# Cross-attention and a routed feed-forward on one core: another order for the first tiles, the ranks and the last norms, shorter roots on VectorE, end waits on SyncE

**Profiler page.** How to read it: one execution, slowest core, us unless ns; L and a number is a source line. 1 busy time by engine, 2 the same in 40 slices (tenths; PEclk the granted TensorE clock), 3 DMA queues, 4 the chain that set the end, 5 groups by cost and what they waited for, 6 DMA issues and landing times.

```text
span 443.8 us, 8803 instructions
## 1 busy us (share of the span) xinstructions
PE 376.3 (85%) x2809; PEld 267.1 (60%) x2809; DVE 276.5 (62%) x561; ACT 211.7 (48%) x335; POOL 151.4 (34%) x249
## 2 busy tenths in 40 slices
PE   3879999999783214689999999999999999999980
PEld 2345556665442112467777777777777777777760
DVE  4676575987969597559876455545554555454540
ACT  1266476877653895436654332433243333333320
POOL 7332040130400147422444434443344334432221
PEclk9999999999997555989999999999999999999996
DMA  8995011110112941111222222221232223222200
GB/s 287 426 423 212 1 48 49 47 50 1 47 49 83 387 194 37 37 16 33 38 37 44 38 48 39 43 33 34 49 49 29 46 43 49 32 42 32 25 3 0
DMA packets 17176, 35.26 MB, mean 79 GB/s; under 512 B 2832, under 2 KB 13328, under 8 KB 16112
## 3 DMA queue, kind: packets, MB, share of 16 engines
q1 hardware_dynamic: 9216, 24.74, 14.4%
q0 software_dynamic: 7488, 9.32, 13.1%
q10 hardware_dynamic: 432, 0.66, 0.4%
HBM read 26.31 MB, written 9.31 MB: 80 GB/s over the span
## 4 chain that ended last, share of the span: by engine, by line
PE 75%; DVE 12%; issue 5%; ACT 3%; DMA 2%; POOL 1%; ACTq 0%; POOLq 0%; DVEq 0%
PE psum L1369 31%; PE psum L1349 6%; PE psum L1385 5%; PE psum L1168 5%; PE psum L1386 5%; PE psum L1387 5%; PE psum L1180 3%; DVE gu L877 2%; PE psum L1153 2%; PE psum L1338 2%; PE psum L1209 2%; PE psum L1222 2%; PE psum L1234 2%; DMA region_a<-in_wv 1%; PE psum L1170 1%
## 5 line engine op out<-in xcount | busy, mean ns | idle before, releaser
L1369 PE MATMUL psum<-gu,region_b 128*128 x936 | 148.0, 315 | 2.5 <-DVE region_b L926 2.5
L1369 PEld LDWEIGHTS psum<-gu,region_b 128*128 128x128 f16 x936 | 92.0, 98 | 48.7 <-issue 3.1
L547 POOL DMA_INDIRECT out<-xn,s_idx x39 | 61.8, 1585 | 145.4 <-DVE xn L1061 136.4
L768 ACT ACTIVATE region_b<-psum 128x768 f16<-128x768 f32 x39 | 31.6, 810 | 78.2 <-PE psum L1349 78.2
L1048 DVE SCALAR_TENSOR_TENSOR region_b<-psum,uinv_tile,region_b 128x352 f32<-128x352 f32 x78 | 45.2, 583 | 35.3 <-PE psum L1369 35.0
L1385 PE MATMUL psum<-region_a,region_b 128*128 x195 | 53.9, 276 | 6.7 <-DVE slot_map L1086 4.5
L1067 DVE TENSOR_TENSOR region_b<-psum,region_b 128x640 f16<-128x640 f32 x39 | 32.1, 823 | 36.2 <-ACT region_b L768 36.2
L1387 PE MATMUL psum<-region_a,region_b 128*128 x195 | 53.9, 276 | 0.0
L1386 PE MATMUL psum<-region_a,region_b 128*128 x195 | 53.9, 276 | 0.0
L760 ACT ACTIVATE region_b<-psum,inv_tile 128x352 f32<-128x352 f32 x78 | 42.8, 553 | 18.9 <-PE psum L1369 16.0
L538 POOL DMA_INDIRECT region_b<-z_rows,g_idx x39 | 42.7, 1094 | 15.7 <-issue 11.5
(11 more groups left out here) (205 smaller groups left out, 557.0 us busy)
## 6 DMA issues: line engine op xcount, KB each, us to landing
gu<-in_w_gu SPq DMA_DIRECT2D x8, 1408.0 KB, 20.2
region_a<-in_w_dn SPq DMA_DIRECT2D x8, 768.0 KB, 9.5
region_b<-in_x SPq DMA_DIRECT2D x4, 512.0 KB, 6.6
out<-region_b SPq DMA_DIRECT2D x4, 512.0 KB, 3.2
z_rows<-z_s SPq DMA_DIRECT2D x4, 512.0 KB, 3.0
region_b<-z_rows,g_idx POOLq DMA_INDIRECT x39, 2.9
out<-xn,s_idx POOLq DMA_INDIRECT x39, 3.8
region_a<-in_wk ACTq DMA_DIRECT2D x1, 256.0 KB, 2.7
```

The lines of the kernel that those rows point to most:

```text
L547: pool.indirect_dma_start(out=out, out_offset=bass.IndirectOffsetOnAxis(ap=s_idx[:, t:t + 1], axis=0), in_=y_out[:, t % 2], in_offset=None ...
L1369: last = pe.matmul(pg[:, c, 0:CW], z[:, k], gu[:, bass.ds(e, 1), part, k, c * CW:(c + 1) * CW] .rearrange("p o n -> p (o n)"), start=(k == ...
```

**Starting point.**

| | us |
|---|---|
| median of 3 runs (lowest to highest) | 445.93 (445.7 to 447.13) |
| the profiled execution | 445.52 |
| its span in the trace | 443.8 |
| TensorE busy | 376.3 (85%) |
| VectorE busy | 276.5 (62%) |
| ScalarE busy | 211.7 (48%) |
| GpSimd busy | 151.4 (34%) |
| share of TensorE in the chain that ended last | 75% |

**Reference program.**

```python
x = x + xattn(layernorm(x), ctx, ctx, wq, wk, wv, wo, mask)
xf = layernorm(x).reshape(-1, 256)
probs = softmax(xf @ w_router.T)                 # 8 experts
topw, topi = top_k(probs, 2)
topw = topw / sum(topw)
combine = einsum('tk,tke->te', topw, onehot(topi))
gate = silu(einsum('th,eih->eti', xf, w_gate))   # inner width 704
up = einsum('th,eih->eti', xf, w_up)
down = einsum('eti,ehi->eth', gate * up, w_down)
x = x + einsum('eth,te->th', down, combine)
```

**Change tried.** Four things are changed. (1) VectorE computes its two sets of inverse roots (first group of x, last group of z) with a function of its own, in 12 instructions instead of 16. (2) TensorE computes ranks and counts before the last weight norm; ScalarE does the exponential before the fourth square, and VectorE copies the norm's sums later, between the slots and their casts. (3) In the first tiles the scales of down come right after gather 0 on GpSimd, ScalarE makes the high half of each down weight one tile earlier, VectorE makes the first low half before the first hidden rows, and TensorE maps the slot weights before gate and up of tile 1 instead of after it. Two waits on stored rows stand ahead of the wait on the indices. (4) SyncE instead of GpSimd waits for the last scatters.

```diff
--- before.py
+++ after.py
@@ -53,6 +53,7 @@
 EP = 32
 EPS = 1e-5
 NEWTON_STEPS = 3 + 3 * 4
+SHORT_STEPS = 2 + 3 * 3
 ZSCALE = 256.0
 HALF_RANGE = 8192.0
 ZS = 5
@@ -354,10 +355,36 @@
                     stage(g, *args)
             return run
 
+        def roots_on_vector(dve, g, which):
+
+
+            link = nt_link[which]
+            base = g * NEWTON_STEPS if which else 0
+            mean, var, root, tmp, shift_by = (mv[:, which, :, 0], *(newton[:, which, i] for i in range(4)))
+
+            def step(ins):
+                nonlocal base
+                base += 1
+                ins.then_inc(link, 1)
+                dve.wait_ge(link, base)
+
+            dve.wait_ge(mv_ready[which], (g + 1) * GT)
+            if g:
+                dve.wait_ge(z_ready, g * GT)
+            step(dve.tensor_scalar(var, mv[:, which, :, 1], EPS, None, ALU.add))
+            step(dve.tensor_scalar(root.bitcast(I32), var.bitcast(I32), -0.5, float(0x5F3759DF),
+                                   ALU.mult, ALU.add))
+            for i in range(3):
+                step(dve.tensor_tensor(tmp, root, root, ALU.mult))
+                step(dve.scalar_tensor_tensor(tmp, tmp, -0.5, var, ALU.mult, ALU.mult))
+                step(dve.scalar_tensor_tensor(root, tmp, 1.5, root, ALU.add, ALU.mult))
+            dve.scalar_tensor_tensor(shift_by, mean, -1.0, root, ALU.mult, ALU.mult).then_inc(root_ready[which], 1)
+
         def roots(eng, g, which):
 
 
-            link, base = nt_link[which], g * NEWTON_STEPS
+            link = nt_link[which]
+            base = g * NEWTON_STEPS if which else (g - 1) * NEWTON_STEPS + SHORT_STEPS
             mean, var, root, tmp, shift_by = (mv[:, which, :, 0], *(newton[:, which, i] for i in range(4)))
 
             def step(ins):
@@ -407,6 +434,8 @@
                 sp.dma_start(z_v[g], z_s[:]).then_inc(z_stored[g % 2], 16)
             for e in range(E):
                 sp.dma_start(dn_raw(e), w_dn[e]).then_inc(dn_loaded[e], 16)
+            for s in range(2):
+                sp.wait_ge(added[s], 16 * (TILES // 2 + 1 - s))
 
 
 
@@ -523,14 +552,14 @@
                                tok16[:].unsqueeze(1).unsqueeze(3).broadcast_to([P, TOPK, NT, TC]),
                                ALU.mult).then_inc(parts, 1)
             pool.wait_ge(x1_stored, 16 * G)
+            for i in range(2):
+                pool.wait_ge(z_stored[i], 16 * (G // 2))
 
             def weights_in_tiles(c, w):
                 pool.tensor_tensor(a_w[:, :, c], a_hot, w.unsqueeze(2).broadcast_to([P, NI, TC]), ALU.mult)\
                     .then_inc(parts, 1)
 
             pool.wait_ge(idx_ready, 1)
-            for i in range(2):
-                pool.wait_ge(z_stored[i], 16 * (G // 2))
 
             def gather(t):
                 if t >= ZS:
@@ -567,9 +596,10 @@
                 step(pool.tensor_scalar(dscale[:], dscale[:], HALF_RANGE, None, ALU.mult))
                 pool.tensor_scalar(dinv[:], dinv[:], 1.0 / HALF_RANGE, None, ALU.mult).then_inc(dscale_ready, 1)
 
-            for t in range(3):
-                gather(t)
+            gather(0)
             down_scales()
+            gather(1)
+            gather(2)
             weights_in_tiles(0, whi16[:])
             weights_in_tiles(1, wlo)
             for t in range(3, ZS):
@@ -579,8 +609,6 @@
                 if t + ZS < TILES:
                     gather(t + ZS)
                 add_rows(t)
-            for s in range(2):
-                pool.wait_ge(added[s], 16 * (TILES // 2 + 1 - s))
 
 
         @block.scalar
@@ -721,12 +749,13 @@
                 norm_x(g + 2)
                 exps(g, 2, 1)
                 norm_z(g - 1)
-            for i in range(2):
-                for half in range(2):
-                    squares(G - 1, i, half)
-            shorten(G - 1)
+            squares(G - 1, 0, 0)
+            squares(G - 1, 0, 1)
+            squares(G - 1, 1, 0)
             act.wait_ge(route, 9)
             act.activation(rt("e", (NT,)), rt("d", (NT,)), ACT.Exp).then_inc(dexp, 1)
+            squares(G - 1, 1, 1)
+            shorten(G - 1)
 
             for e in range(E):
                 act.wait_ge(dn_loaded[e], 16)
@@ -762,14 +791,15 @@
                 if t + 1 < TILES:
                     act.wait_ge(gu_prod, 4 * t + 4)
                     z_high(t + 1)
-                if t < E:
-                    down_high(t)
+                if t + 1 < E:
+                    down_high(t + 1)
                 act.wait_ge(th_prod, t + 1)
                 act.activation(ht_hi, ps_h[:, 0:IC * P].rearrange("p (c n) -> p c n", c=IC),
                                ACT.Copy).then_inc(hth_ready, 1)
 
             act.activation(silu_in[:], silu_in[:], ACT.Silu)
             z_high(0)
+            down_high(0)
             act.wait_ge(route, INV_STEP)
             for t in range(TILES):
                 act_tile(t)
@@ -795,7 +825,7 @@
             dve.wait_ge(x_loaded[0], 16)
             stats(0, 0)
 
-            roots(dve, 0, 0)
+            roots_on_vector(dve, 0, 0)
             dve.wait_ge(root_ready[0], 1)
             for j in range(GT // 2, GT):
                 dve.tensor_scalar(xn[:, j], x_s[:, 0, j], newton[:, 0, 1, j:j + 1], newton[:, 0, 3, j:j + 1],
@@ -889,7 +919,7 @@
                                 ps_n[:, 0:P].rearrange("p (j e) -> p j e", e=EP)[:, :, 0:E]).then_inc(l_ready, 1)
 
             def last_norm():
-                roots(dve, G - 1, 1)
+                roots_on_vector(dve, G - 1, 1)
                 dve.wait_ge(root_ready[1], G)
                 dve.wait_ge(zt_prod, (G - 1) * GT)
                 dve.wait_ge(z_stored[(G - 2) % 2], 16 * (G // 2))
@@ -970,7 +1000,6 @@
             with nc.allow_low_precision(reason="counts up to 16 are exact in float16"):
                 link(dve.tensor_reduce(n16[:], m16[:].rearrange("p n e -> p e n"), AX.X, ALU.add))
             assert (m_step, steps[0]) == (M_STEP, M_STEP + 1), steps
-            move_norms(G - 1)
 
             w = rt("w", (TOPK, NT))
             dve.wait_ge(dexp, 1)
@@ -999,6 +1028,7 @@
 
             link(dve.tensor_scalar(r2_i32[:], r_i32[:], P - 1, None, ALU.bitwise_and),
                  dve.tensor_scalar(r3_i32[:], r_i32[:], 7, None, ALU.arith_shift_right))
+            move_norms(G - 1)
             link(dve.tensor_copy(row[:], r2_i32[:]), dve.tensor_copy(col[:], r3_i32[:]))
             assert steps[0] == ROW_STEP, steps
             link(dve.tensor_tensor(a_hot, iota16[:, 0:TC].unsqueeze(1).broadcast_to([P, NI, TC]),
@@ -1074,13 +1104,9 @@
                 dve.scalar_tensor_tensor(dn_part(e, 1), dn_raw(e), dscale[:, e:e + 1], dn_part(e, 0),
                                          ALU.mult, ALU.subtract).then_inc(dlo_done, 1)
 
+            down_low(0)
             hidden(0)
             z_low(1)
-            turned_low(0)
-            down_low(0)
-            hidden(1)
-            z_low(2)
-            down_low(1)
 
             dve.wait_ge(w_map_prod, 1)
             dve.tensor_copy(slot_map[:, 1:3], ps_y[:, 0:2 * TC].rearrange("p (c n) -> p c n", c=2))\
@@ -1096,9 +1122,8 @@
             dve.tensor_tensor(w_slot[:], w_slot[:], e_tile[:], ALU.mult).then_inc(w_ready, 1)
             dve.wait_ge(w_ready, 3)
 
-            weigh(0)
-            turned_low(1)
-            for t in range(2, TILES):
+            turned_low(0)
+            for t in range(1, TILES):
                 hidden(t)
                 if t + 1 < TILES:
                     z_low(t + 1)
@@ -1106,7 +1131,7 @@
                     down_low(t)
                 weigh(t - 1)
                 turned_low(t)
-                if t < 2 + KC:
+                if 2 <= t < 2 + KC:
                     low(E - 1, t - 2)
             weigh(TILES - 1)
 
@@ -1304,8 +1329,6 @@
                 scores(g, 3, 0)
                 turn_p(g, 2, 1)
                 scores(g, 3, 1)
-            norms(G - 1)
-
             pe.wait_ge(const_done, CONST_B)
             pe.wait_ge(route, M_STEP)
             rank = ps_n[:, 0:NT * E]
@@ -1316,6 +1339,7 @@
                           start=False, stop=(i == NT - 2))
             pe.wait_ge(route, M_STEP + 1)
             pe.matmul(ps_o[:, 0:E], ones16[:], n16[:], start=True, stop=True).then_inc(counts, 1)
+            norms(G - 1)
 
             pe.wait_ge(route, HOT_STEP - 1)
             pe.wait_ge(parts, 4)
@@ -1395,15 +1419,14 @@
             pe.wait_ge(lo_done, KC * (E - 1))
             e_of.append(gate_up(0, e_of[0]))
             turn_z(1)
-            pe.wait_ge(dsum_moved, 1)
-            e_of.append(gate_up(1, e_of[1], turned=0))
-            turn_z(2)
-
             pe.wait_ge(parts, 6)
             for i in range(NI):
                 last = pe.matmul(ps_y[:, 0:2 * TC], b_hot[i // NT][:, i % NT],
                                  a_w[:, i].rearrange("p c n -> p (c n)"), start=(i == 0), stop=(i == NI - 1))
             last.then_inc(w_map_prod, 1)
+            pe.wait_ge(dsum_moved, 1)
+            e_of.append(gate_up(1, e_of[1], turned=0))
+            turn_z(2)
```

**Predicted.** From last norm to first tiles, it took a chain through all engines, not TensorE's work, as the bound. Its terms, -0.8 + 1.5 - 3.2 - 0.3 = -2.8 us, went with a forecast of 442.9 us, range 439.8 to 445.3.

**Outcome.** The kernel now needs 1.1% more time.

The changed kernel took 452.13 us (median of 4 runs, 450.43 to 452.37) beside 446.53 us for the kernel before on the same chip: 1.0108 times as long, with a 95% interval of 1.0074 to 1.0142. The profiled execution took 452.12 us, its span 450.4 us, 6.6 us more than the 443.8 us of before.

What follows compares the result with a forecast made beforehand.

Steps and rivals of the forecast that it cites:

- the reordering: First tiles: the new order takes away most of TensorE's 4.52 us wait before down of tile 0; elsewhere the change touches little.
- GpSimd's scales shut out by VectorE: Routing: each small GpSimd scale step waits for a whole VectorE pass, a_tok comes last, indices 1 to 2 us later.
- the first tiles: First tiles: less TensorE waiting before down of tile 0, but GpSimd passes before the slot-weight map; 2.5 to 3.5 us gained.
- the roots: Last norm: 12 root steps instead of 16, which took 3.19 us, save 0.8 us on the chain.
- the end waits: End of the kernel: the changed waits gain about 0.3 us.
- The way to a loss that the prediction named: First tiles: the map's wait on GpSimd holds TensorE as long as the old wait and lowers its clock, giving 446.5 us.

**Why the prediction was wrong.**

The forecast was 442.9 us with a range from 439.8 to 445.3, 3 us below the 445.93 us from which it started (its terms add to 2.8); measured were 452.13 us, 5.6 us above the 446.53 us of the kernel before. Most of its terms came out near their size. What turned the sign is a part of the change to which it gave no price.

**The step that failed: the reordering was priced for the first tile alone.** The prediction said that the new order in the first tiles takes away TensorE's wait of 4.52 us before the first down product, and that outside the stretch from the last norm to the first tiles the change touches little. But ScalarE also makes the high half of each down weight of experts 1 to 7 one tile earlier. Such a half overwrites raw weights that VectorE's low half of the expert before it still reads. In the old place that low half was a tile old; one tile earlier it is only then being made. ScalarE stood for it six times between tile 1 and tile 7, 21.3 us in all, and its copy of the turned hidden rows stood behind that wait in its program, so VectorE and then TensorE's down product came late. The six steps from tile 1 to tile 7 took 45.54 us instead of 38.42, and 6.2 us of the difference are TensorE's own waits. With the high halves of experts 1 to 7 alone put back into their old tile, the six tiles took 38.41 us and the kernel 444.56 us, 7.57 us below the changed kernel and 0.3% below the kernel before, inside the forecast range. This is the main cause of the measured loss.

**It is the place of the wait, not the early work.** With the high halves still one tile early but behind the copy, the six tiles took 39.14 us and the kernel 445.35 us. ScalarE still waited for the low half, but the copy that TensorE's down product needs next had been made; 0.7 us more than before stayed.

**Right: GpSimd's scales shut out by VectorE.** The prediction expected VectorE to reach the counts 1.5 us sooner and the slots' token indices to come 1 to 2 us later all the same. Counted from the last norm of z, the counts came 1.48 us sooner; from there to the indices took 15.15 us instead of 12.02, a net loss of 1.65 us. GpSimd's scale steps, 0.20 to 0.25 us before, lasted 1.43, 2.21 and 2.29 us, each to the end of a one-hot pass of VectorE, and GpSimd's own one-hot product, a_tok, came last. With the seven scale steps moved behind a_tok, that stretch took 12.09 us and the kernel 449.19 us. The Trainium skill, "SBUF — State Buffer", section "Who interferes with whom", says that a VectorE instruction with two SBUF inputs contends with a GpSimd instruction that reads SBUF, and that the ports over which they contend are an exclusive lock; the trace agrees, with 0.25 us turned into 2.29 us.

**Right in kind, a little too large: the first tiles.** From gate and up of tile 0 to the turn of tile 1 TensorE took 18.72 us instead of 20.93, a gain of 2.21 us where 2.5 to 3.5 were expected. The wait before down of tile 0 fell from 4.52 to 0.43 us, and this down ran at the high clock, 1.88 us instead of 3.53 to the next turn (the granted clock there was 0.53 before and 1.00 after). But TensorE stood 2.51 us for GpSimd's passes before the slot-weight map, and gate and up of tile 0 took 6.44 us instead of 5.60. The way to a loss that the prediction named, that the map's wait holds TensorE as long as the old one, is not what happened.

**Right: the roots.** The last norm's 12 steps took 2.38 us instead of 3.19.

**Too small: the end waits.** The prediction gave 0.3 us. From the last scatter to the end it was 8.23 us instead of 9.58, a gain of 1.35 us. The three variants of the changed kernel, in which SyncE waits at the end as well, showed 8.2 to 8.3 us, and the old kernel with the short roots, in which GpSimd waits, 9.5. This part of the change was not run alone.

**Not forecast: 2.49 us before the last norm.** In the profiled execution of the changed kernel the granted clock was 0.69 from 25 to 30 us and 0.68 from 115 to 120 us, where it was 1.00 in the kernel before. With the shorter roots alone in the old kernel the clock was 1.00 in both stretches and the time was not above that of the kernel before; in the changed kernel with the high halves put back into their old tile, or behind the copy, it was 1.00 too, and with the scale steps moved behind a_tok it was 0.66, from 115 to 120 us alone. The last norm's roots began at 138.00 and 138.03 us in the first two of these and at 140.03 in the third, beside 140.27 in the changed kernel and 137.78 in the kernel before, so the delay goes with a fall of the clock. The mean granted clock of one and the same kernel differs between executions (0.930 to 0.948 in the ten runs with the high halves in their old tile), and the kernel before ranged from 444.82 to 450.42 us in 35 runs. So these falls may well be chance, but that is not shown; whether the changed kernel meets them more often is open, and four runs of it are too few. As an estimate, without them its span would be 4.1 us above that of before (6.60 - 2.49), and the loss in the tiles alone, 7.12 us, is still more than that.

**What to carry to other kernels.**

Work that is moved earlier on one engine takes its waits along: for every wait that it carries, ask when the thing waited for is made in the new place, and what stands behind the wait in that engine's program. A step that runs in a loop has to be priced in all of its turns, not only in the first, where the trace shows the gap. If early work has to wait, put it behind what other engines need next.

**What the runs showed of the hardware.**

An instruction of GpSimd on 6 elements a partition that took 0.25 us in the kernel before took 2.29 us while VectorE ran a one-hot pass with both inputs in SBUF. After each of three passes in a row one GpSimd instruction came through, so this part of a chain of seven steps moved at one step per pass (1.43, 2.21 and 2.29 us). With SyncE instead of GpSimd waiting for the last scatters, the end from the last scatter on was 8.2 to 8.3 us in four kernels, beside 9.5 to 9.6 in the two in which GpSimd waits.
